# One-hot rows of a histogram laid out in groups of four columns

**Trace summary.** How to read it: one execution, slowest core, us unless ns; L and a number is a source line. 1 busy time by engine, 2 the same in 40 slices (tenths; PEclk the granted TensorE clock), 3 DMA queues, 4 the chain that set the end, 5 groups by cost and what they waited for, 6 DMA issues and landing times. The chain is left out here.

```text
span 3140.0 us, 38590 instructions
## 1 busy us (share of the span) xinstructions
PE 2691.2 (86%) x13932; PEld 1250.9 (40%) x13932; DVE 1886.4 (60%) x3031; ACT 1379.9 (44%) x1549; POOL 276.8 (9%) x264
## 2 busy tenths in 40 slices
PE   6886999999999999998599997888656344999999
PEld 4662222222222222224356554645445222444444
DVE  3664888888888888873766653555468346122222
ACT  1334999999999999970111110042000000221221
POOL 1120000000000000001000000310133462000000
PEclk9897999999999999998698888888778666999999
DMA  1112000000100000001201000000000020100110
GB/s 50 42 45 101 8 8 8 8 14 14 55 8 8 8 8 8 8 1 57 94 21 40 27 7 1 3 2 1 6 4 4 5 58 3 47 20 20 40 20 13
DMA packets 60701, 70.28 MB, mean 22 GB/s; under 512 B 20490, under 2 KB 46734, under 8 KB 60046
## 3 DMA queue, kind: packets, MB, share of 16 engines
q1 hardware_dynamic: 55698, 67.19, 7.2%
q0 software_dynamic: 4864, 1.27, 0.8%
HBM read 51.09 MB, written 17.34 MB: 22 GB/s over the span
## 5 line engine op out<-in xcount | busy, mean ns | idle before, releaser
L621 ACT ACTIVATE program_residual<-attention_s_ps,attention_neg_bound 128x1024 f32<-128x1024 f32 x684 | 712.1, 1116 | 37.7 <-PE attention_s_ps L539 20.6
L539 PE MATMUL attention_s_ps<-attention_q_stack,k_stacks 128*128 128x512 f16 x2048 | 521.8, 383 | 32.0 <-DMA attention_q_stack<-qk_scratch 23.7
L621 ACT ACTIVATE attention_probs<-attention_s_ps,attention_neg_bound 128x1024 f32<-128x1024 f32 x340 | 356.6, 1115 | 18.9 <-PE attention_s_ps L539 10.3
L539 PEld LDWEIGHTS attention_s_ps<-attention_q_stack,k_stacks 128*128 128x128 f16 x2048 | 158.7, 98 | 514.6 <-ACT program_residual L621 241.6
L551 PE MATMUL attention_o_ps<-program_residual,v_all 128*32 128x512 f32 x2736 | 329.1, 599 | 0.0
L645 DVE TENSOR_TENSOR attention_quad_sums<-attention_half_sums 128x1024 f32<-128x1024 f32 x256 | 313.6, 1225 | 8.8
L2442 DVE TENSOR_TENSOR moe_gated_hidden<-moe_hidden,moe_gate_rows 128x512 f32<-128x512 f32 x128 | 87.8, 691 | 340.9 <-ACT moe_hidden L2428 328.1
L2408 PE MATMUL moe_hidden_ps<-graph_normed,experts_w_sb 128*128 x512 | 241.6, 597 | 8.5 <-SPq L45 5.2
L2400 PE MATMUL moe_y_ps<-moe_gated_hidden,experts_w_sb 128*128 128x512 f32 x512 | 238.8, 594 | 0.0
L638 DVE TENSOR_TENSOR attention_half_sums<-program_residual 128x1024 f32<-128x1024 f32 x172 | 204.4, 1219 | 50.3 <-ACT program_residual L621 50.3
L638 DVE TENSOR_TENSOR attention_half_sums<-attention_probs,program_residual 128x1024 f32<-128x1024 f32 x172 | 204.5, 1219 | 43.7 <-ACT program_residual L621 43.7
(11 more groups left out here) (412 smaller groups left out, 3156.3 us busy)
## 6 DMA issues: line engine op xcount, KB each, us to landing
k_stacks<-qk_scratch SPq DMA_DIRECT2D x64, 128.0 KB, 2.8
attention_q_stack<-qk_scratch SPq DMA_DIRECT2D x64, 128.0 KB, 2.8
expert_raw<-in_edges SPq DMA_DIRECT2D x16, 512.0 KB, 4.8
moe_gate_rows<-gates_scratch SPq DMA_DIRECT2D x8, 1024.0 KB, 9.4
qkv_x_in<-in_x SPq DMA_DIRECT2D x8, 512.0 KB, 4.6
qk_scratch<-qkv_k_parts SPq DMA_DIRECT2D x32, 128.0 KB, 2.0
program_residual<-in_x SPq DMA_DIRECT2D x1, 4096.0 KB, 12.3
keys_scratch<-expert_key_chunk SPq DMA_DIRECT2D x8, 512.0 KB, 3.0
```

The costliest lines, as they stand in the source:

```text
L539: mm = nc.tensor.matmul(s_ps[:, n % AHEAD, i], kst[:, j, t * P:(t + 1) * P], qst[:, G % 2, j], start=True, stop=True)
L621: nc.scalar.activation(slot(n), s_ps[:, n % AHEAD], ACT.Exp, bias=nbias[:, h:h + 1], scale=1.0 / (QS * KS)).then_inc(exp_done, 1)
```

**Old kernel.**

- median of 3 runs: 3136.7 us
- profiled execution, its own time: 3141.73 us
- its span in the trace: 3140.0 us
- TensorE matmul busy: 2691.2 us (86%)
- VectorE busy: 1886.4 us (60%)
- ScalarE busy: 1379.9 us (44%)
- mean granted TensorE clock: 0.909

**Computes.**

```python
N_EDGES = 1048576
edge_index = jax.random.randint(..., (2, N_EDGES), 0, B * N, jnp.int32)   # B * N = 65536
...
src = jnp.concatenate([edge_index[0], loops])
dst = jnp.concatenate([edge_index[1], loops])
e = jax.nn.leaky_relu(a_src[src] + a_dst[dst], negative_slope=0.2)
e_max = jax.ops.segment_max(e, dst, num_segments=M)
ee = jnp.exp(e - e_max[dst])
denom = jax.ops.segment_sum(ee, dst, num_segments=M)
```

**Modification.** The one-hot tiles, before [value, column], become [group of four columns, value, column in the group]. The table of values that they are compared with shrinks from 64x64 to 64x4 elements and is repeated over the 16 groups. TensorE's operands for one key column go from a step of 64 elements to a step of 4. The count of instructions and of elements written per block stays.

```diff
+    NEAR = 4
...
-        self.iota = m.sb("hist_iota", [P, self.HI, HB], BF16)
-        self.oh_lo = m.sb("hist_one_hot_lo", [P, self.bufs, self.LO, HB], BF16)
-        self.oh_hi = m.sb("hist_one_hot_hi", [P, self.bufs, self.HI, HB], BF16)
+        self.iota = m.sb("hist_iota", [P, self.HI, self.NEAR], BF16)
+        self.oh_lo = m.sb("hist_one_hot_lo", [P, self.bufs, HB // self.NEAR, self.LO, self.NEAR], BF16)
+        self.oh_hi = m.sb("hist_one_hot_hi", [P, self.bufs, HB // self.NEAR, self.HI, self.NEAR], BF16)
...
-        dve.tensor_copy(self.iota[:], self.iota_i[:].rearrange("p (v o) -> p v o", o=1).to_broadcast([P, self.HI, HB]))\
+        dve.tensor_copy(self.iota[:], self.iota_i[:].rearrange("p (v o) -> p v o", o=1).to_broadcast([P, self.HI, self.NEAR]))\
...
         for v, oh, size in ((self.lo, self.oh_lo, self.LO), (self.hi, self.oh_hi, self.HI)):
-            dve.tensor_tensor(oh[:, buf], self.iota[:, 0:size],
-                              v[:, at * HB:(at + 1) * HB].rearrange("p (o c) -> p o c", o=1).to_broadcast([P, size, HB]),
-                              ALU.is_equal).then_inc(self.hot, 1)
+            groups = v[:, at * HB:(at + 1) * HB].rearrange("p (g o c) -> p g o c", o=1, c=self.NEAR)
+            shape = [P, HB // self.NEAR, size, self.NEAR]
+            dve.tensor_tensor(oh[:, buf], self.iota[:, 0:size].rearrange("p (o v) c -> p o v c", o=1).to_broadcast(shape),
+                              groups.to_broadcast(shape), ALU.is_equal).then_inc(self.hot, 1)
...
         for c in range(HB):
-            mm = nc.tensor.matmul(self.tile(c), self.oh_lo[:, buf, :, c], self.oh_hi[:, buf, :, c],
+            mm = nc.tensor.matmul(self.tile(c), self.oh_lo[:, buf, c // self.NEAR, :, c % self.NEAR],
+                                  self.oh_hi[:, buf, c // self.NEAR, :, c % self.NEAR],
                                   start=False, stop=False, skip_group_check=True)
```

**Outcome.** New time over old: 0.9631, so faster.

The changed kernel takes 3024.45 us (median of 4 runs, 3022.14 to 3030.87) against 3137.39 us for the kernel before (4 runs, 3134.74 to 3155.47): a ratio of 0.9631, 95% interval 0.9592 to 0.9671, or 113 us less. The profiled execution's span went from 3140.0 to 3020.9 us and the mean granted clock from 0.909 to 0.924.

A forecast was written before the change was run, and what follows sets the result against it. TensorE was taken to bound the expert stage; shorter blocks (49 us), the clock behind them (9) and the smaller constant copy (2) gave 3137 - 60 = 3077 us. Likeliest 3076 us, range 3046 to 3114.

The forecast's parts named there:

- What bounds the stage: Expert stage: TensorE bounds it, with 24 blocks of 64 small products in its queue, 5.34 us each, 128 us together.
- The pitch of a small product after the change: Blocks of small products: 83 ns a column falls to 54, each block 1.9 us shorter; 26 blocks save 49 us.
- The clock behind a block: Hidden passes behind a block: half clock costs 0.76 us; sparing half the cases, 12 times 0.76, saves 9 us.
- VectorE's writes with inner runs of four: VectorE's one-hot writes of 4096 elements, 2284 ns so far: no sign of a cost for short runs.
- The smaller constant copy: Copy of the constant table of values, made smaller: saves 2 us at most.
- VectorE's spare time: Expert stage: VectorE waits 13.93 us a chunk for TensorE, enough to absorb writes that take twice the time.
- the case that VectorE gets slower: VectorE's writes at 5.0 us: a chunk needs 50.7 us against 48.3, total 3156 us; slower by over 1%: 0.03.

**Why the prediction was wrong.**

The direction and the mechanism were right and the size was not: 3024.45 us lies below the range of 3046 to 3114, and the gain was 113 us where 60 was forecast.

The main cause of the measured outcome is the step at which TensorE reads the two one-hot operands. With only that step changed from 64 elements to 4, and VectorE's writes and tables as before, the kernel took 3027.67 us, ratio 0.9638; with only VectorE's side changed it took 3141.83 us, ratio 1.0008. In the traces the blocks (the 64 small products of one set of key columns) gave 85 us of the gain. The groups behind them (the four expert passes that follow a block), nearly all of which no longer run at half clock, gave another 28.

- **What bounds the stage** (TensorE, with 24 blocks of 64 small products in its queue): right. The stage shortened by 109.0 us, of which the blocks are 78.5 us.
- **The pitch of a small product after the change** (an estimate of 54 ns, from 83 ns scaled by durations of contiguous products): this step failed. It measured 32 ns at step 4. A ratio of durations does not give the ratio of pitches: the matmul's duration went from 357 to 237 ns, a factor of 0.66, while the pitch went from 83 to 32 ns, a factor of 0.39. Many products are under way at once, and most of one's duration stayed when the pitch fell. The stated bounds, 34 to 51 ns, were too slow at both ends, and moving to 54 for caution made it worse. The blocks and the count stage gave 85 us (78.5 + 6.5) where 49 were summed.
- **The clock behind a block** (9 us: half of the blocks spared, 0.76 us each): mis-sized twice. The group behind a block took 3.03 us on average and now takes 1.86, so each cost 1.17 us and nearly all were spared: 28 us. In the block that the prediction read, the next group starts at 1702.81 us, 2.91 us behind the block, where 1.82 is usual: 1.09 us. The 0.76 comes out if one counts only to 1702.38, where the weight load ahead of that group starts, and takes off 1.72. That this is the clock and not the block's length is shown by two kernels with equal blocks of 4.14 us, each with another operand grouped: the one whose clock fell took 3103.10 us, the other 3074.41. That half of the blocks would be spared was a guess without a row; with the columns laid out in groups of eight 15 of 24 were.
- **VectorE's writes with inner runs of four** (no cost expected): right, 2284 ns before and 2285 after. The ground given for it, one float32 operation of 128 elements at 292 ns, was thin.
- **The smaller constant copy** (2 us at most): the first copy went from 2294 to 294 ns, but no gain is seen in the total. With the small table and TensorE's old step the kernel took 3141.83 us, ratio 1.0008.
- **VectorE's spare time** (13.93 us read in one chunk, 34.4 us of own work): right, the first seven chunks have 10.4 to 16.4 us. The prediction used it only for the case that VectorE gets slower; it is also the cap on what faster blocks can give, and it was nearly reached. From one chunk's start on TensorE to the next went from 48.9 to 34.9 us on average, and VectorE needs 34.7. When TensorE read neighbouring elements (step 1), the blocks fell by another 21 us in all and the stage by only 6.2.

On the step: the Trainium skill, "SBUF — State Buffer", section "SBUF: two separate sides", has 16-byte lines, full bandwidth where at least two accesses hit a line, and a penalty for each crossing into a new one. By that, step 4 in 2-byte elements would be free and steps 8 and 64 alike. The measurements agree in kind, with the largest jump between step 4 and step 8, and differ in the rest: 18, 32, 63 and 83 ns a column at steps 1, 4, 8 and 64. Here the measurement decides. That such lines are the cause of the jump is not shown.

Not settled: what decides whether the clock falls behind a block. With the stationary operand (the one in the weight load) at step 64 and the other at step 4 it fell behind 16 of 24, with the two swapped behind none, and with both at step 8 behind some early blocks and no late one, though all of these blocks last 4.0 to 4.1 us. Nor is it settled why step 64 is slower than step 8 or how the reads of the two operands overlap.

**What to carry to other kernels.**

When TensorE reads small 2-byte operands with a step, look early at the distance between neighbouring elements. Where the producer can write them near to each other, try it: here VectorE paid nothing for inner runs of four. Take a pitch from the starts of a row of instructions, never from a ratio of their durations; where no row has the new pitch, make the range wide enough for one well below what durations suggest. Count the passes behind a slow block too: here the clock's part was worth a third as much as the blocks' own (28 us beside 85). Then look at what the other engine has to spare: here it was 13.9 us a chunk on average, and the change used nearly all of it.

**What was not expected of the hardware.**

- Small products cost by their reading pattern (64 columns loaded, 64 streamed): 18 ns at step 1 for both operands, 32 at step 4, 63 at step 8, 83 at step 64; with one operand at step 4 and the other at step 64 it is 65, whichever is the far one.
- With a step of 4 or 64 elements that pitch did not depend on TensorE's clock: a block granted 0.50 throughout took 2.07 and 5.32 us, and the averages over all blocks, most of them at full clock for most of their length, are 2.07 and 5.34. At step 1 it did: 1.13 us at full clock, 1.85 at half.
- TensorE's clock fell behind a block in which the profile shows it busy throughout. With the stationary operand at step 64 and the moving one at step 4 the granted clock was 0.52 behind one block of 4.1 us and 1.00 behind the next, and the group behind was slow in 16 of 24 cases; with the two swapped and a block of the same length the group was slow in none. With both at step 8 and blocks of 4.0 us it was 0.53 behind an early block and 1.00 behind a late one.
- A 2-byte comparison on VectorE of 4096 elements took 2284 to 2285 ns, with inner runs of 64 and one input repeated, and with inner runs of four and both inputs repeated.
